# Two mergers of stages in a two-layer token model: setup with tokens and weight products, and memory with routing

## The edit

Setup, tokens and products become one stage (`front_stage`): the token row has its own semaphore, index and token rows are broadcast in two parts, each chunk's token comparison moves to GpSimd, the embedding is kept with two sequences side by side on 128 partitions, the norm is put into the projection's weights, its root goes from GpSimd's power to ScalarE's square root, and angles, masks and products are spread among the token chunks. Memory and routing become one stage (`recall_route_stage`): normalisation, router and slots of a chunk follow in the turns after its memory, and the units of slots are (0), (1), (2, 3), (4), (5), (6), (7) in place of (0), (1), (2), (3), (4, 5), (6, 7). The output biases are added at the beginning of the grouped stage, with sequences in pairs on 128 partitions, and 4 filler matmuls a chunk there stand in place of 64.

```diff
-            setup_stage(nc, S, A)
-            L, pairs = weights_to_load(S, A, tb)
-            token_stage(nc, S, A["slot_x"], pairs)
-            product_stage(nc, S, L)
+            L, products, pairs = weights_to_load(S, A, tb)
+            front_stage(nc, S, A, L, pairs, products)
...
-            memory_stage(nc, S, A)
...
-                route_stage(nc, S, A)
+                recall_route_stage(nc, S, A)
                 experts_stage(nc, S, A)
             grouped_stage(nc, S, A)
```

The front's VectorE program and its new scaling:

```diff
+            def scale(c):
+                r = c % 2
+                dve.wait_ge(rooted, c + 1)
+                norm_st.do(V.tensor_scalar(nrm[:, r, :], nrm[:, r, :], 1e-12, None, ALU.max))
+                norm_st.do(V.reciprocal(nrm[:, r, :], nrm[:, r, :]))
+                if c >= 2:
+
+                    dve.wait_ge(projected, c - 1)
+                V.tensor_tensor(w_scaled[:, r, :, :], bc(S.w_inT[:, :].unsqueeze(1), [128, NP2, D]),
+                                bc(nrm[:, r, :].unsqueeze(2), [128, NP2, D]), ALU.mult).then_inc(scaled, 1)
...
+            prepare()
+            mark(0)
+            mark(1)
+            angles()
+            sum_squares(0)
+            connect(0)
+            scale(0)
+            for c in range(NCH):
+                if c + 2 < NCH:
+                    mark(c + 2)
+                if c > 0:
+                    finish(c - 1)
+                if c + 1 < NCH:
+                    sum_squares(c + 1)
+                    connect(c + 1)
+                    scale(c + 1)
+                if c == 0:
+                    copy_sines()
+                    masks()
+                if c == 1:
+                    copy_phases()
+                if c == NCH - 2:
+                    weigh_outputs()
+            finish(NCH - 1)
+            dve.wait_ge(stat_rooted, 1)
+            late_st.done(V.reciprocal(S.rstd[:, :], S.rstd[:, :]))
+            put_products()
```

The merged stage's programs of VectorE, TensorE and ScalarE:

```diff
+            for c in range(NCH + 2):
+                if c < NCH:
+                    mask(c)
+                if 1 <= c <= NCH:
+                    invert(c - 1)
+                if c >= 2:
+                    choose(c - 2)
+                if c < NCH:
+                    measure(c)
+                if c - 2 in unit_at:
+                    slots(*unit_at[c - 2])
+                if c < NCH:
+                    add_out(c)
+                    measure_sum(c)
...
+            for c in range(NCH + 2):
+                if c < NCH:
+                    retrieve(c)
+                if c + 1 < NCH:
+                    score(c + 1)
+                if c < NCH:
+                    project(c)
+                if 1 <= c <= NCH:
+                    turn_x(c - 1)
+                if c - 2 in unit_at:
+                    rank_rows(*unit_at[c - 2])
+                if 1 <= c <= NCH:
+                    router(c - 1)
+                if c + 2 < NCH:
+                    if c - 2 in unit_at:
+                        sl.after(pe, ("ranks taken", unit_at[c - 2][0]))
+                    turn_rows(c + 2)
...
+            for c in range(NCH + 1):
+                if c < NCH:
+                    copy_comb(c)
+                if c >= 1:
+                    normal(c - 1)
+                    copy_x(c - 1)
+                if c < NCH:
+                    root(c)
+                if c + 2 < NCH:
+                    copy_rows(c + 2)
+                if c < NCH:
+                    root_h(c)
```

The biases, in the grouped stage (VectorE, then TensorE):

```diff
+            combine(0)
+            for c in range(NCH):
+                if c + 1 < NCH:
+                    combine(c + 1)
+                add_biases(c)
+            dve.wait_ge(biased, NCH)
             add_experts(0)
...
-            spin(64)
...
+            pe.wait_ge(S.b2_in, 32)
+            turn_combs(0)
+            for c in range(NCH):
+                if c + 1 < NCH:
+                    turn_combs(c + 1)
+                biases(c)
+                spin(4, 0)
             turn_x(0)
```

More of the change, by code:

```diff
@@ new lines, in all_chunks, with has_second, measure_h, normalise @@
+def all_chunks(eng, chunk):
+    for c in range(NCH):
+        chunk(c, c % 2, min(c, 2), c < NCH - 1)
+def has_second(c):
+    return c + 2 < NCH
+def measure_h(nc, S, st, c, stats):
+    V = nc.vector
+    for k in range(CH):
+        st.done(V.bn_stats(stats[:, k, :], S.h[:, c * CH + k, :]))
+    st.wait()
+    for k in range(CH):
+        st.done(V.bn_aggr(S.stat[:, c * CH + k, :], stats[:, k, :]))
+    st.wait()
+def normalise(nc, S, st, dst, tiles):
+    V = nc.vector
+    st.do(V.tensor_tensor(dst, S.h[:, tiles, :], bc(S.stat[:, tiles, 0:1], [128, CH, D]), ALU.subtract))
+    st.do(V.tensor_tensor(dst, dst, bc(S.rstd[:, tiles].unsqueeze(2), [128, CH, D]), ALU.mult))
@@ L93, in setup_stage, with front_stage @@
+def front_stage(nc, S, A, L, pairs, products):
+    NP2 = CH // 2
     with ExitStack() as ctx:
@@ L123, in setup_stage @@
[L123 to L129, removed]
+        idx_in = [sem(f"idx_in{k}") for k in range(2)]
+        xbc_in = [sem(f"x_bc_in{k}") for k in range(2)]
@@ new lines, in angles @@
+            def angles():
+                st = late_st
+                st.start(dve)
+                do = st.do
+                do(V.tensor_tensor(S.nhd2[:, :], ang[:, P:P + NW], ang[:, P:P + NW], ALU.mult))
+                do(V.tensor_scalar(S.nhd2[:, :], S.nhd2[:, :], -0.5, None, ALU.mult))
+                do(V.tensor_scalar(ang[:, P:P + NW], ang[:, P:P + NW], 0.1, None, ALU.mult))
+                do(V.tensor_scalar(turns[:, :], ang[:, :], float(1 / (2 * np.pi)), ROUND, ALU.mult, ALU.add))
+                do(V.tensor_scalar(turns[:, :], turns[:, :], -ROUND, None, ALU.add))
+                for c in TWO_PI_PARTS:
+                    do(V.scalar_tensor_tensor(ang[:, :], turns[:, :], -c, ang[:, :], ALU.mult, ALU.add))
+                do(V.tensor_scalar(ang[:, :], ang[:, :], PI_BELOW, -PI_BELOW, ALU.min, ALU.max))
+                st.mark("angle")
@@ new lines, in masks, with copy_sines @@
+            def masks():
+                do = late_st.do
+                do(V.tensor_scalar(S.triS[:, :], triS_f[:, :], -1.0, None, ALU.add))
+                do(V.tensor_scalar(rec_row[:, :], S.iota_free[:, :], 1.0, None, ALU.add))
+                do(V.reciprocal(rec_row[:, :], rec_row[:, :]))
+                do(V.tensor_tensor(S.cmean[:, :], rec_row[:, :], S.triC[:, :], ALU.mult))
+            def copy_sines():
+                dve.wait_ge(angled, 3)
+                late_st.done(V.tensor_copy(S.pcs[:, :, :], sincos[:, :, 0:P]))
+                late_st.done(V.tensor_copy(S.dcs[:, :, :], sincos[:, :, P:P + NW]))
+                for k in range(2):
+                    late_st.done(V.tensor_copy(pdup[:, k, :, :], sincos[:, :, 0:P]))
+                late_st.mark("pdup")
@@ new lines, in put_products @@
+            def put_products():
+                dve.wait_ge(multiplied, 1)
+                for half in (0, D):
+                    late_st.done(V.tensor_copy(S.w1k[half:half + D, D:128], S.ps[6][D:128, 320:384]))
+                dve.wait_ge(weights_in, 16 * len(pairs))
+                late_st.done(V.tensor_tensor(S.b1c[D:128, :], S.ps[6][D:128, 384:385], L.ksk_b1[D:128, :], ALU.add))
+                late_st.done(V.tensor_tensor(S.out_row[:, :], S.ps[7][:, 320:384], L.out_b[:, :], ALU.add))
+                late_st.done(V.tensor_copy(S.out_c[:, 0:D], S.ps[7][:, 384:448]))
+                late_st.mark("rows put")
@@ new lines, in mark @@
+            def mark(c):
+                r = c % 2
+                hot_st.start(dve, c)
+                tok = bass.ds(c * W, W)
+                dve.wait_ge(idx_in[0 if c < 2 else 1], 16)
+                if c >= 2:
+                    dve.wait_ge(embedded, c - 1)
+                hot_st.done(V.tensor_scalar(onehot[:, r, :], S.idx_bc[:, tok], S.iota_part[:, 0:1], None, ALU.is_equal))
+                hot_st.done(V.tensor_scalar(onehot_last[:, r, :], S.idx_bc[0:3, tok], float(T), None, ALU.is_equal))
+                hot_st.mark("one-hot")
+                hot_st.end()
@@ new lines, in finish @@
+            def finish(c):
+                st = fin_st
+                st.start(dve, c)
+                out = S.ps[4 + c % 2][:, 0:CH * (D + 1)].rearrange("p (k d) -> p k d", d=D + 1)
+                dve.wait_ge(gathered, c + 1)
+                st.do(V.reciprocal(wgt[:, :], out[:, :, D]))
+                st.do(V.tensor_tensor(wgt[:, :], wgt[:, :], S.maskT[:, c * CH:c * CH + CH], ALU.mult))
+                for k in range(CH):
+                    st.done(V.scalar_tensor_tensor(S.h[:, c * CH + k, :], out[:, k, 0:D], wgt[:, k:k + 1], S.b_oah[:, :],
+                                                   ALU.mult, ALU.add))
+                st.mark("taken")
+                st.wait()
+                measure_h(nc, S, st, c, stats)
+                st.mark("measured")
+                st.end()
@@ new lines, in _ @@
+            for dst, src in products:
+                sp.dma_start(dst, src, allow_slow_non_contiguous=True).then_inc(products_in, 16)
```

(175 more changed lines are left out.)

1142 lines of the change are left out of this document (443 added, 699 removed).

## The computation

```python
# tokens: position embedding, normalised along the sequence, projected, spread over a graph of equal tokens
pe = emb_table[(length - coo) * mask];  pe = pe / max(sqrt(sum(pe*pe, axis=1)), 1e-12)
h = einsum('bji,bjh->bih', A_in, einsum('bth,oh->bto', pe, W_in)) + b_oah
# phase memory: content and gated values read back by phase, layer norm, output projection, residual
combined = mh_out + kv_ret
x = x + (layernorm(combined) * ln_g + ln_b) @ out_w + out_b
# mixture of 64 experts, the best 2 of each token (x normalised before it)
topk_logits, topk_idx = top_k(x @ Wr + br, 2);  gates = softmax(topk_logits)
out = sum_e combine[:, e] * (relu(x @ W1[e] + b1[e]) @ W2[e] + b2[e])
# then: residual, attention in groups (10 heads), residual, mixture of 8 experts, residual
```

## Where the time went without the edit

| quantity | value |
|---|---|
| median of 3 runs | 756.47 us (752.91 to 758.19) |
| profiled execution, its own time and its span | 755.7 us, 754.0 us |
| busy: TensorE, VectorE, ScalarE, GpSimd | 65%, 67%, 31%, 33% |
| setup: until the token stage's first operation | 23.7 us |
| token stage: until the products' first operation | 81.8 us |
| products: until the projection's first operation | 94.0 us |
| projection and phases: until the memory's first matmul | 219.7 us |
| memory: until routing's first operation | 264.4 us |
| routing, with biases: until the experts' first operation | 379.4 us |
| experts: until the grouped stage's first gather | 458.6 us |

### Its profile

One profiled execution on the slowest core, in us unless ns is written; L12 is line 12 of the kernel. 1 busy time (PEld: TensorE's weight loads), 2 busy tenths in 40 slices (PEclk: granted clock), 3 DMA queues, 4 the chain that ended last, 5 costly groups with the idle time before them and its releaser, 6 DMA issues. The chain is left out here.

```text
span 754.0 us, 11878 instructions
## 1 busy us (share of the span) xinstructions
PE 492.3 (65%) x4133; PEld 351.6 (47%) x4134; DVE 505.5 (67%) x1676; ACT 234.6 (31%) x426; POOL 249.3 (33%) x327
## 2 busy tenths in 40 slices
PE   0598599500029653423779998565677768999997
PEld 0366467400027543312668783232344343777676
DVE  4688443499967858787367881376888853576666
ACT  0122132591005252100113330133444544444441
POOL 2122032175900007757445654566562000000000
PEclk9999999855559855565559998967978987999998
DMA  4035000000000096000025551011010000000000
GB/s 174 17 65 223 1 2 1 0 0 0 0 1 1 1 191 172 26 20 24 17 57 133 128 114 36 14 22 22 18 21 9 2 2 0 8 8 8 15 8 15
DMA packets 62169, 29.75 MB, mean 39 GB/s; under 512 B 48187, under 2 KB 59227, under 8 KB 61342
## 3 DMA queue, kind: packets, MB, share of 16 engines
q1 hardware_dynamic: 41118, 20.60, 10.7%
q10 hardware_dynamic: 16896, 4.20, 2.5%
q0 software_dynamic: 4096, 4.20, 2.2%
HBM read 17.44 MB, written 11.54 MB: 38 GB/s over the span
## 5 line engine op out<-in xcount | busy, mean ns | idle before, releaser
L1322 POOL DMA_INDIRECT slot_x<-xn,slot_u x64 | 63.9, 999 | 97.2 <-DVE slot_u L1263 78.3
L1778 POOL DMA_INDIRECT yg<-slot_y,slot_u x64 | 62.0, 969 | 28.7 <-issue 18.2
L2172 PE MATMUL banks<-w,hid 128*128 128x64 f32 x512 | 65.1, 281 | 0.0
L2172 PEld LDWEIGHTS banks<-w,hid 128*128 128x128 f32 x512 | 60.7, 195 | 7.2 <-issue 7.2
L2060 DVE TENSOR_TENSOR parts<-banks,share 128x512 f32<-128x512 f32 x32 | 34.4, 1074 | 36.3 <-PE banks L2172 36.3
L1035 PE MATMUL banks<-ident,qk_rows 128*128 128x128 f32 x32 | 6.1, 322 | 74.7 <-PEq L764 74.7
L1602 POOL COPY w1e<-w 64x128 f32 x128 | 39.4, 308 | 41.0 <-PE banks L1494 24.3
L2232 ACT ACTIVATE hid<-banks,b 128x512 f32<-128x512 f32 x64 | 40.3, 684 | 34.8 <-PE banks L2163 34.8
L1507 PE MATMUL banks<-w2e,hidT 128*128 128x64 f32 x256 | 35.7, 290 | 6.2 <-DVE hidT L1578 6.2
L1035 PEld LDWEIGHTS banks<-ident,qk_rows 128*128 128x128 f32 x32 | 3.9, 159 | 75.7 <-issue 75.0
L1821 PE MATMUL banks<-x3T,qkT 64*128 64x512 f32 (+1 forms) x96 | 30.4, 717 | 12.8 <-DVE h L1739 9.6
(11 more groups left out here) (384 smaller groups left out, 1257.7 us busy)
## 6 DMA issues: line engine op xcount, KB each, us to landing
slot_x<-zeros SPq DMA_DIRECT2D x4, 1024.0 KB, 7.0
w<-in_w SPq DMA_DIRECT2D x2, 2048.0 KB
xs<-slot_x SPq DMA_DIRECT2D x32, 128.0 KB, 2.4
slot_y<-ys ACTq DMA_DIRECT2D x32, 128.0 KB, 1.9
x_bc<-in_x SPq DMA_DIRECT2D x1, 2048.0 KB
idx_bc<-idx_scratch SPq DMA_DIRECT2D x1, 1024.0 KB, 4.7
slot_x<-xn,slot_u POOLq DMA_INDIRECT x64, 2.1
yg<-slot_y,slot_u POOLq DMA_INDIRECT x64, 2.5
```

Of the source, the lines that this page charges most:

```text
L1322: nc.gpsimd.indirect_dma_start(A["slot_x"], bass.IndirectOffsetOnAxis(ap=S.slot_u[:, j, b:b + 1], axis=0), S.xn[:, b, :], None).then_inc(s ...
L1778: nc.gpsimd.indirect_dma_start(yg[:, j, b, :], None, A["slot_y"], bass.IndirectOffsetOnAxis(ap=S.slot_u[:, j, b:b + 1], axis=0)).then_inc( ...
L2172: last = M(y_bank(k)[:, D * e:D * e + D], hid[:, r, e, T * k:T * k + T], S.w2_1[:, e, :], start=False, stop=(e == E1 - 1))
```

## On the chip

Faster: a run takes 2.9% less time than it did.

| | median | runs, lowest to highest | ratio to the kernel before, 95% interval |
|---|---|---|---|
| kernel before | 755.06 us | 4, 752.91 to 758.19 | |
| kernel after | 733.89 us | 4, 730.5 to 735.25 | 0.9709 [0.9684, 0.9734] |

The change takes 2.9% off.

The account below looks back on a forecast made before the run. No engine was taken to be at its peak; short stages that fill, drain and meet barriers made the path. 756.5 - 20 (front) - 14 (memory, routing) + 12 (biases) = 734.5 us; predicted 735, between 718 and 750 us.

Parts of the forecast that it names:

- −20 us for the front: Setup, tokens and products before projection: merged, they were to take 20 us off, projection having begun at 94.04 us.
- −14 us for memory with routing: Merged memory and routing stage: ends near 363 us where the old stage ran to 378.9 us; 14 us off.
- +12 us for the biases in the grouped stage: Biases before the first residual addition: first gather hides about 12 us, some 12 us remain before the reciprocal root.
- about 6 us for the token row: Start of the front: its own semaphore lets VectorE start on the token indices about 6 us earlier.
- 5.5 for angles and masks: Front: angles and masks moved out of the way, saving another 5 to 6 us.
- two chunks of drain at 5.5: Front's token loop: two of the eight token chunks' worth of drain less; token period perhaps 5.5 us.
- half of the products' 12: End of the front: the products, at 81.8 to 94.0 us, were to be half hidden.
- eight chunks at 0.9 less: Front's token loop: token period falls from 6.4 us to perhaps 5.5 us, held by VectorE.
- an end at 363 in place of 378.9 us: Merged memory and routing: eight chunks, filling turns and the last unit's scatters end near 363 us.
- VectorE's full turn: Merged stage: VectorE does memory's 5 us and routing's 9 us per chunk, about 14.5 us; GpSimd no longer the limit.
- The step that failed: Sum behind the front: −14 us for memory with routing and +12 us for the biases, added directly to the time.
- The rival: Engines wait within merged turns, stage ends from 379 us, biases cost 15, front gives 12: 759 us; no separate chance given.

## Afterwards

### Why the prediction came true, and where its terms were off

The forecast was 735 us and the kernel takes 733.89 us. It was the sum of three terms: −20 us for the front, −14 us for memory with routing, +12 us for the biases in the grouped stage. The sum was right by luck: a front that was sized too small made up for two costs that had no term.

**The main cause is the merged front.** Put alone into the kernel before, it gives 729.67 us (0.9679 [0.9642, 0.9715]); the rest of the change alone gives 757.42 us (1.0043 [1.0016, 1.0069]), slightly slower. The 2.9% gain is the front's. The sections of the two traces say the same: 25.3 us less until the projection, and 2.9 us more in everything behind it.

**The front: 25.3 us, not 20.** The forecast's 20 was not the sum of its own terms: about 6 us for the token row, 5.5 for angles and masks, two chunks of drain at 5.5, half of the products' 12 and eight chunks at 0.9 less come to some 36 us, and what overlaps among them was not said. By the parts that the traces show:

- Until the first token comparison, 23.74 to 11.91 us, that is 11.8 us. The forecast had about 6 for the token row's own semaphore and 5 to 6 for moving angles and masks out of the way. The total was right, its division wrong. With the row made to wait again, the comparison came 2.8 us later (14.67 us); another 1.9 us are there even so (mask at 7.93 instead of 9.87 us, with an early group that no longer holds the token broadcast), and 7.1 us come from angles, masks and phases that no longer stand before the first chunk (from mask to comparison 13.9 us before, 6.7 us with the row waiting).
- From there to the last chunk's statistics, 57.5 us before and 52.1 after: 5.4 us, with the angles, masks and roots now inside. The forecast had 5.5 us for a chunk; it is 5.07 us in the middle of the loop, against 6.4 before.
- From these statistics to the projection, 12.8 us before and 4.7 after: 8.1 us. The forecast had the products half hidden, so about 6; more than that is hidden.
- So, held against the sum of 20, two terms were sized too small: the drain and the shorter period, for which it left 2 to 3 us (20 less 6, 5.5 and 6) and which gave 5.4, and the products. Held against the forecast's own words (11 us of drain and 7 of period), the first of the two was far too large.

All of it reaches the end: with the front alone, the first root of the grouped stage comes 26.5 us earlier, and the span is 26.5 us shorter. Which part of the front brings how much of the time is read from the rows; only the token row's semaphore was taken back by itself.

**Memory with routing: 13.1 us, as forecast (14), by the mechanism forecast.** (The forecast's own milestones, an end at 363 in place of 378.9 us, give 16.) VectorE's full turn was put at 14.5 us and takes 14.0 to 15.8; GpSimd is no longer the limit, and stands idle for 23 us between units of slots beside 64 × 1.26 = 81 us of issuing, though for only 2.4 us of it in the second half. The last scatter ends 139.7 us into the stage in place of 150.4, which is 10.7 of the 13.1 us; the rest is that no biases stand behind it.

**The biases: 10.7 us, as forecast (12).** They take 22.7 us of VectorE at the begin of the grouped stage (423.07 to 445.73), 2.8 us a chunk where 3.2 had been put, and 12.0 us of it are hidden under the first gather, as put. (Eight chunks at 3.2 less 12 are 13.6 us, not 12.) With the biases left out the first root came 14.4 us behind the first gather; with them there, 25.2.

**The step that failed is the net of these last two.** The forecast was −14 + 12 = −2 us for everything behind the front, as if each term were the change of the path's end; with the front put back to its three stages it measured 757.42 us, about 2 to 3 us more than the kernel before. Two costs behind them were put at nothing without a reason: the experts' stage, 4.3 us longer (82.6 against 78.3 us), and the time behind the grouped stage's last root, 3.9 us longer (167.2 against 163.3 us), whose cause is open. For the experts: the bias matmuls had kept TensorE at work until the experts began; with them gone it sat idle for 15.3 us, and the granted clock stayed at 0.50 (1.2 GHz) until 28 us into the stage, where it had been 15.7 us before. With the bias block put back to that place, at the end of the merged stage, the experts took 78.1 us, the first root came 14.5 us behind the gather, and the kernel took 725.85 us (0.9609 [0.9572, 0.9646]), 8 us below the full change. So moving the biases to the grouped stage costs about 8 us.

**What the merger of memory and routing is worth stays open.** With the biases at the end of the merged stage the kernel is some 4 to 5 us faster than with the front alone (0.9609 against 0.9679 [0.9642, 0.9715]; the intervals just touch). The traces give that to the bias block and not to the merger: as it now is (in pairs, with fillers between, partly at the full clock) it takes 23.0 us in place of 31.0, while VectorE gets to it 130.4 us into the merged stage, and 128.2 us into the stages before they were merged. The scatters end earlier by the merger, but the stage's end doesn't wait for them as long as the biases stand there (332.8 against 347.9 us). The shorter block behind unmerged stages was not run.

That the low clock makes the stage longer is seen in its turns: 6.36 us at 0.50, 4.0 us at full clock, and two turns more at 0.50. That TensorE's idleness before the stage keeps the clock low agrees with every kernel that was run: the stage took 82.5 to 84.9 us in all those where the biases were moved away or left out, and the clock rose 28 to 35 us into it; it took 78.1 to 78.7 us in the three where they end the stage before, and the clock rose 15 to 16 us into it. That is not isolated, though: 32 filler matmuls, meant to fill the idle time, ended 7 us before the stage and changed nothing in it, so that TensorE at work right up to the stage was tried only with the biases themselves.

The Trainium skill, "TensorE: Matmul & The Clock Gate" (Part 1: The HAM clock gate), names two levels, 1.2 GHz when idle and 2.4 GHz when busy. The trace agrees with both levels (0.50 and 1.00 granted), but not with "busy" as the condition: from 352 to 368 us of the full change TensorE was busy 16.00 of 16.00 us at 0.50.

**The rival did not happen.** It was that the engines would wait for one another in each merged turn, for a time of 759 us. The full turns came out at 14.0 to 15.8 us where 14.5 had been forecast, and with the front put back the first copy of an expert's weights came at 363.73 us, where it was at 380.31 before.

**Left open.** Behind the last root the four kernels that were run with the biases in the grouped stage take 165.9 to 170.1 us, and the four with 64 fillers there 163.3 to 163.7 us. In the full change the granted clock falls to 0.55 in 715.6 to 723.6 us of a span of 731.6, with TensorE busy all the time; with the biases in the merged stage it is 1.00 at the same distance from the end, as in the other three with 64 fillers. The biases and the fillers changed places together, and what ties either to the end of the kernel was not tried.

### What to carry to other kernels

When a stage loses work at its tail, price the next stage's begin too: with the bias matmuls at its tail gone, the next stage's clock rose 12 us later, and it took 4.3 us more. Work moved under a transfer is free only as far as the transfer is long (12.0 of 22.7 us here), and two moves that cancel in a sum are best taken apart: the move of the biases cost about 8 us, and the merger's 10.7 us on the scatters showed in the kernel's time only where something else no longer ended the stage. The cheap gain was in start-up: three short stages with barriers, each filling and draining, gave 25 us when their work was interleaved, and it all arrived at the end.

### What the hardware showed that was not expected

- Behind bias matmuls that ran up to the experts' begin the clock rose 15 to 16 us into the stage; behind 8.35 us of fillers that ended 7 us before it the grant was 0.50 to 0.52 until 368 us, as with no fillers.
- The clock stayed low under full load: from 352 to 368 us of the full change TensorE was busy 16.00 of 16.00 us at 0.50.
- A VectorE product of two SBUF tiles (`w_scaled`, 128 x 128) takes 1.02 us beside a GpSimd subtraction and 0.29 us otherwise. VectorE and GpSimd in the full change:

```profile
42.43 1.02 DVE L402 TENSOR_TENSOR w_scaled<-w_inT,nrm 128x128 f32<-128x128 f32 x1
...
52.58 0.29 DVE L402 TENSOR_TENSOR w_scaled<-w_inT,nrm 128x128 f32<-128x128 f32 x1
```

```profile
42.27 1.04 POOL L504 TENSOR_TENSOR differ<-x_bc,xT 128x512 int32<-128x512 int32 x1 [4.04 <-DVE graph L381]
```

The Trainium skill, "SBUF — State Buffer" (Who interferes with whom), says that a VectorE instruction with two SBUF inputs contends with a GpSimd instruction that reads SBUF. These rows agree: the product starts at 42.43 us inside the subtraction (42.27 to 43.31) and ends at 43.45, just behind it. It is 0.7 us in each of five of the eight chunks, and no run here took it out.
